# Two long attentions written out without loops, and a turn of maxima moved by two tiles

## The chip, the cores and the metric

One NeuronCore of a Trainium2 chip runs the whole program. The metric is the device time of one execution in microseconds (us). Its engines are TensorE (PE, with its weight loads shown apart as PEld), VectorE (DVE), ScalarE (ACT), GpSimd (POOL) and SyncE (SP, which here only issues DMAs).

## The reference

Eight residual stages over x, which is 8 x 512 x 128 in float32, that is 4096 tokens of 128 channels: attention, experts, attention, experts, a two-way state-space layer, experts, attention, experts. The change touches the first and the third stage. Both hold a softmax attention with 16 heads of 8 channels over sequences of 512 tokens:

```python
# stage 1 (keys and values of 8 heads, each for two query heads; no mask)
scores = jnp.einsum('bsnd,btnd->bnst', q4, k4) * scale
probs = jax.nn.softmax(scores, axis=-1)
a_dot = jnp.einsum('bnst,btnd->bsnd', probs, v4)
# stage 3 (16 heads of keys; causal)
scores = jnp.where(mask, jnp.einsum('bhqd,bhkd->bhqk', q, k) / jnp.sqrt(d), -jnp.inf)
o = jnp.einsum('bhqk,bhkd->bhqd', jax.nn.softmax(scores, axis=-1), v)
```

The rest of the two stages (projections, a compressive memory, token-parameter layers) and the other stages are the same before and after.

## The kernel before

The function `attend` serves both attentions, the second with `causal` set. NB = 8 chunks are the 8 sequences of 512 tokens; a chunk has 16 heads, and each head 4 tiles of 128 queries, so 64 tiles of scores. Four heads make a group, here called a quarter of a chunk (16 tiles).

A quarter is done twice over on PE. First `score_tile` computes the scores with the queries on the partitions (L1054, with a mask matmul L1057 in the causal call); DVE reduces each tile to its row maxima (L1180). The tiles go through three PSUM banks `sc`; `slot(i)` numbers the places, and `bank_free` makes PE wait until the place three earlier has been reduced, or copied. When a quarter's 16 tiles are reduced, GpSimd splits the negated maxima into three bf16 parts (`split`, L995 to L1003). Then PE turns them with four small matmuls against an identity into the next place of `sc` (`turn`, L1102): the turn takes a place of its own among the tiles. DVE copies the turned rows out (`copy_rows`, L1170), GpSimd stores them to DRAM and loads them back into three rows of q (L1022, L1025). After that `scores_of_keys` (L1071, mask L1074) computes the scores again with the keys on the partitions, now with the maxima already subtracted by these three rows; ACT takes the exponential (L1138), and `products` multiplies by the values (L1089). ACT evacuates each quarter's result (L1146), and SP stores it (L923).

The order is written out by hand. PE's `body(b, A, B, k)` runs over eight waves w of four steps j; each step issues one head's `scores_of_keys` of work that lies four waves back (so in the first half of a chunk it is of chunk b - 1), then two score tiles, and after j = 1 and j = 3 half of the products. A turn comes in the even waves, after j = 1, that is after the first four tiles of the next quarter. DVE copies after the first head of a quarter, in the same place. Engines meet through counting semaphores only (`scored`, `maxed`, `max_parts`, `max_turned`, `max_copied`, `max_stored`, `max_loaded`).

Chunks 0 and 1 are straight-line code on all engines; chunks 2 to 7 are three turns of a loop over two chunks (`Fori` in `steps`, L883), with waits on values computed in registers; the last half chunk is straight again. SP has its own loop (L959) over chunks 2 to 5. In each chunk SP loads q and k of the next chunk in four groups of 12 DMAs (L912, L916), two of them at the chunk's head, and v (L930).

Of the kernel before, what the change touches and what calls it, by code (L numbers as in the profile page):

```python
# [19 lines left out]
NB = 8  # L20
# [16 lines left out]
def chunk(c):  # L37
    return bass.ds(c * L, L)
# [14 lines left out]
def alone(eng, S):  # L53


    eng.sem_inc(S.passed, 1)
# [768 lines left out]
def attend(nc, S, a):  # L825
# [10 lines left out]
    with ExitStack() as ctx:  # L836
# [22 lines left out]
        block = ctx.enter_context(nc.Block())  # L859


        if a.causal:
            SPAN = [[(0, 0, L), (L, P, L - P)], [(0, 2 * P, 2 * P), (2 * P, 3 * P, P)]]
        else:
            SPAN = [[(0, 0, L), (L, 0, L)]] * 2

        def slot(i):

            return i + sum(1 for h in range(4) if i >= 16 * h + 4)

        def turn_slot(h):
            return 17 * h + 4

        TILE_AT = {slot(i): i for i in range(64)}

# [3 lines left out]
        def steps(eng, body):  # L879

            body(0, True, False, 0)
            body(1, True, True, 1)
            with eng.Fori(1, NB // 2) as i:  # L883
                for k in range(2):
                    body(2 * i + k, True, True, k)
            body(NB, False, True, 0)

        def waves(b, A, B):

            for w in range(8):  # L890
                if w < BEHIND:
                    yield w, (b - 1 if B else None), w + 8 - BEHIND, 1
                else:
                    yield w, (b if A else None), w - BEHIND, 0

        nB = call * NB

        @block.sync
        def _(sp):
            def load(b, g, k, first=False):  # L900
                if first:
                    if k == 0:
                        sp.wait_ge(s.q_ready, 4 * call + g + 1)
                        sp.wait_ge(s.k_ready, 4 * call + g + 1)
                else:

                    sp.wait_ge(s.st_done, (nB + b - 2) * 32 + 8 * g + 8)
                alone(sp, S)
                n = 4 // HK
                for i in range(3):  # L910
                    r = 3 * DH * i
                    sp.dma_start(q[k][r:r + 3 * DH, 4 * g:4 * g + 4, :],  # L912
                                 a.q_rows[4 * g:4 * g + 4, :, chunk(b)].rearrange("h r n -> r h n")
                                 ).then_inc(s.stack[k][g], 16)
                    for j in range(3):
                        sp.dma_start(kk[k][r + DH * j:r + DH * j + DH, n * g:n * g + n, :],  # L916
                                     a.k_rows[n * g:n * g + n, DH * i:DH * i + DH, chunk(b)].rearrange("h r n -> r h n")
                                     ).then_inc(s.stack[k][g], 16)

            def store(b, g):  # L920
                sp.wait_ge(s.evacuated, (nB + b) * 4 + g + 3)
                alone(sp, S)
                sp.dma_start(a.pv[bass.ds(b, 1), g].rearrange("o p n -> (o p) n"),  # L923
                             pv_sb[g % 2][:, :]).then_inc(s.pv_stored[g % 2], 16)

            def load_v(b, k, first=False):
                if not first:
                    sp.wait_ge(s.v_ready, nB + b - 1)
                alone(sp, S)
                sp.dma_start(v_in[k][:, :, :], a.v[chunk(b), :].rearrange("(t p) c -> p t c", p=P)  # L930
                             ).then_inc(s.v_loaded[k], 16)

            def body(b, A, B, k):

                first = isinstance(b, int) and b == 0
                last = isinstance(b, int) and b == NB - 1
                if A and not last:
                    for g in range(2):
                        load(b + 1, g, 1 - k, first=first)
                    load_v(b + 1, 1 - k, first=first)  # L940
                for g in range(1, 4):
                    if B:
                        store(b - 1, g)
                    if A and not last and g < 3:
                        load(b + 1, g + 1, 1 - k, first=first)
                if A:
                    store(b, 0)

            for g in range(4):
                load(0, g, 0, first=True)  # L950
            load_v(0, 0, first=True)
            for r in (ROWS, ROWS + 28):
                sp.dma_start(q[1][r:r + 28, :, :], q[0][P - 28:P, :, :]).then_inc(s.zeroed, 16)
                sp.dma_start(kk[1][r:r + 28, :, :], kk[0][P - 28:P, :, :]).then_inc(s.zeroed, 16)
            sp.wait_ge(s.zeroed, 64 * call + 64)

            body(0, True, False, 0)
            body(1, True, True, 1)
            with sp.Fori(1, NB // 2 - 1) as i:  # L959
                for k in range(2):  # L960
                    body(2 * i + k, True, True, k)
            body(NB - 2, True, True, 0)
            body(NB - 1, True, True, 1)
            body(NB, False, True, 0)
            for k in range(2):
                sp.wait_ge(s.pv_stored[k], 16 * 2 * (nB + NB))
# [64 lines left out]
        def _(pe):  # L1031
# [65 lines left out]
            def turn(b, g, at, reduced):  # L1097

                pe.wait_ge(s.max_parts, 4 * (nB + b) + g + 1)
                pe.wait_ge(s.maxed, reduced)  # L1100
                for t in range(TC):
                    last = nc.tensor.matmul(sc[0:16, at % 3, t * P:(t + 1) * P], max_part[:, t, :, :].rearrange("p i h -> p (i h)"),  # L1102
                                            S.ident_b[:, :], start=True, stop=True)
                last.then_inc(s.max_turned, 1)

            def body(b, A, B, k):
                for w, bb, wb, odd in waves(b, A, B):
                    kb = k ^ odd
                    for j in range(4):
                        if bb is not None:  # L1110
                            scores_of_keys(bb, wb, j, kb)
                        if A:
                            score_tile(b, 2 * w + j // 2, 2 * j % 4, k)
                            score_tile(b, 2 * w + j // 2, 2 * j % 4 + 1, k)
                        if j == 1 and w % 2 == 0:
                            h = w // 2
                            reduced = (nB + b) * 64 + (16 * h + 1 + 1 if A else 0) + 3
                            if h > 0 and A:
                                turn(b, h - 1, turn_slot(h), reduced)
                            elif h == 0 and B:  # L1120
                                turn(b - 1, 3, turn_slot(0), reduced)
                        if j % 2 == 1:
                            if w == BEHIND:
                                if B:
                                    products(b - 1, 7, k ^ 1, j // 2)
                            elif bb is not None:
                                products(bb, wb - 1, kb, j // 2)
# [32 lines left out]
        @block.vector  # L1160
        def _(dve):
            for g in range(4):
                n = KVH // 4
                nc.vector.memset(kk[0][64:P, n * g:n * g + n, :].bitcast(F32), TWO_ONES).then_inc(s.k_ready, 1)

            def copy_rows(b, g):
                dve.wait_ge(s.max_turned, 4 * (nB + b) + g + 1)
                if not (isinstance(b, int) and b == 0 and call == 0 and g < 2):
                    dve.wait_ge(s.max_stored, 16 * (4 * (nB + b) + g - 1))
                nc.vector.tensor_copy(max_row[g % 2][:, :], sc[0:16, turn_slot((g + 1) % 4) % 3, :]).then_inc(s.max_copied, 1)  # L1170

            def body(b, A, B, k):
                if not A:
                    copy_rows(b - 1, 3)
                    return
                for n in range(H):
                    for t in range(TC):
                        w = (t + 1) * P if a.causal else L
                        dve.wait_ge(s.scored, (nB + b) * 64 + 4 * n + t + 1)
                        nc.vector.tensor_reduce(top[:, t, n:n + 1], sc[:, slot(4 * n + t) % 3, 0:w], AX.X, ALU.max  # L1180
                                                ).then_inc(s.maxed, 1)
                    if n % 4 == 0:
                        if n > 0:
                            copy_rows(b, n // 4 - 1)
                        elif B:
                            copy_rows(b - 1, 3)

            steps(dve, body)
    if a.causal:
# [1654 lines left out]
```

## Time and profile before

| | us |
|---|---|
| median of 3 runs | 3841.3 |
| lowest and highest | 3835.31 and 3842.39 |
| the profiled execution, its own time | 3844.73 |
| its span in the profile | 3842.9 |
| first attention, from its first score tile to its last product | about 156 to 577 |
| second attention | about 1258 to 1630 |

Over the whole span PE is busy for 3287.0 us (86%), DVE for 2511.1 (65%), ACT for 1815.2 (47%) and GpSimd for 1215.3 (32%). A mean share hides what limits a stage: the rows further down are taken from the two attentions alone. In a timeline row the bracket at the end is the idle time of the engine before it, with what ended it; "issue" there means that nothing which the profile shows was waited for.

### The profile page before, as it was taken

How to read it: one execution, taken by the hardware profiler on the slowest of the kernel's cores; microseconds unless marked ns; L12 is line 12 of the kernel's file. 1: busy time of each engine (PE TensorE's matmuls, PEld its weight loads, DVE VectorE, ACT ScalarE, POOL GpSimd, SP SyncE). 2: the span in 40 equal slices, each digit the busy share in tenths (PEclk: the TensorE clock that was granted, in tenths of full speed). 3: DMA queues.
4: the chain of work that ended last, by engine and by line, in shares of the span. 5: the costliest groups of instructions: out<-in, count | busy, mean ns of one | idle time of the engine just before them, and what ended most of it. 6: DMA issues, size and time to landing. Idle time of an engine off the chain costs nothing. (4 is left out here: it accounts for less than half of the span.)

```text
span 3842.9 us, 43665 instructions
## 1 busy us (share of the span) xinstructions
PE 3287.0 (86%) x12549; PEld 1549.1 (40%) x12621; DVE 2511.1 (65%) x4198; ACT 1815.2 (47%) x2852; POOL 1215.3 (32%) x1024
## 2 busy tenths in 40 slices
PE   7799998999986698877998688878888789579999
PEld 5422224444443354443544233333333254444443
DVE  6788864443356576654443899999999944546544
ACT  4366662444444255523333677676676623212221
POOL 3211110000003222200000899999899910210000
PEclk7699998999987799968898899999899889779999
DMA  3222101000003523100001343343333310000000
GB/s 106 74 66 63 60 28 28 1 0 1 1 28 86 113 89 90 49 25 1 1 1 42 132 147 144 132 154 132 143 143 136 128 42 1 2 0 1 0 1 22
DMA packets 112301, 231.81 MB, mean 60 GB/s; under 512 B 27589, under 2 KB 82267, under 8 KB 94619
## 3 DMA queue, kind: packets, MB, share of 16 engines
q1 hardware_dynamic: 108026, 228.02, 17.9%
q0 software_dynamic: 4096, 1.59, 0.2%
q8 instruction: 91, 1.49, 0.2%
q14 instruction: 88, 0.71, 0.1%
HBM read 191.46 MB, written 34.87 MB: 59 GB/s over the span
## 5 line engine op out<-in xcount | busy, mean ns | idle before, releaser
L1180 DVE TENSOR_REDUCE a_top<-a_sc 128x1 f32<-128x512 f32 (+3 forms) x1024 | 545.1, 585 | 166.4 <-PE a_sc L1057 96.6
L2220 DVE TENSOR_TENSOR_SCAN a_g<-a_decay,a_drive 128x512 f32<-128x512 f32 x512 | 588.0, 1201 | 36.7 <-ACT a_drive L2140 36.4
L2283 POOL TENSOR_TENSOR a_g<-a_g,a_spread 128x1024 f32<-128x1024 f32 x256 | 599.6, 2359 | 29.6 <-DVE a_g L2220 29.2
L1138 ACT ACTIVATE a_prob<-a_st 128x1024 f32<-128x1024 f32 (+2 forms) x512 | 419.1, 862 | 318.0 <-PE a_st L1074 201.2
L2000 PE MATMUL a_y<-a_g,ident 128*128 128x512 f32 x1024 | 493.6, 623 | 55.6 <-POOL a_g L2283 52.4
L708 DVE TENSOR_TENSOR f_s<-f_a,f_spread 128x512 f32<-128x512 f32 x392 | 269.4, 687 | 383.0 <-PE f_y L550 171.6
L541 PE MATMUL f_hid<-h,f_w 128*128 128x512 f32 x784 | 406.1, 600 | 0.0
L550 PE MATMUL f_y<-f_s,f_w 128*128 128x512 f32 x784 | 401.8, 595 | 1.6 <-DVE f_s L708 1.6
L2000 PEld LDWEIGHTS a_y<-a_g,ident 128*128 128x128 f32 x1024 | 202.0, 202 | 343.1 <-issue 245.4
L1054 PE MATMUL a_sc<-a_k,a_q 96*128 96x512 bf16 (+3 forms) x1024 | 308.8, 357 | 35.1 <-DMA a_k<-a_k_rows 32.9
L2124 ACT ACTIVATE a_decay<-a_delta,a_capped_a 128x512 f32<-128x512 f32 x512 | 331.3, 708 | 6.6 <-DVE a_g L2220 5.9
L605 ACT ACTIVATE f_a<-f_hid,f_b,f_norms 128x512 f32<-128x512 f32 x256 | 198.7, 777 | 255.3 <-PE f_hid L541 254.1
L1071 PE MATMUL a_st<-a_q,a_k 128*128 128x512 bf16 (+1 forms) x952 | 265.9, 343 | 6.7 <-DMA a_q<-a_max_rows 2.0
L2259 POOL TENSOR_TENSOR a_pd<-a_du_s,a_spread 128x1024 f32<-128x1024 f32 x112 | 264.7, 2363 | 0.1
L2140 ACT ACTIVATE a_drive<-a_pd 128x512 f32<-128x512 f32 x224 | 131.7, 596 | 225.8 <-DVE a_g L2220 220.5
L1089 PE MATMUL a_pv<-a_prob,a_v 128*32 128x512 f32 (+3 forms) x2048 | 235.4, 525 | 0.6 <-ACT a_prob L1138 0.3
L550 PEld LDWEIGHTS f_y<-f_s,f_w 128*128 128x128 f32 x784 | 146.8, 190 | 195.5 <-issue 176.7
L623 POOL CAST f_gates_f<-f_gates_b 96x512 f32<-96x512 bf16 x24 | 14.7, 611 | 653.4 <-ACT f_gates_b L586 653.4
L605 ACT ACTIVATE f_a<-f_hid 128x512 f32<-128x512 f32 x136 | 81.2, 597 | 290.9 <-PE f_hid L538 290.8
L541 PEld LDWEIGHTS f_hid<-h,f_w 128*128 128x128 f32 x784 | 148.7, 192 | 158.5 <-issue 152.2
L756 DVE TENSOR_TENSOR f_m<-f_a,f_hid 128x512 f32<-128x512 f32 x136 | 93.6, 688 | 182.1 <-ACT f_a L605 181.7
L1071 PEld LDWEIGHTS a_st<-a_q,a_k 128*128 128x128 bf16 x1024 | 89.5, 98 | 254.7 <-ACT a_prob L1138 120.6
(379 smaller groups left out, 5058.2 us busy)
## 6 DMA issues: line engine op xcount, KB each, us to landing
a_spread<-a_bc_rows SPq DMA_DIRECT2D x128, 1024.0 KB, 4.6
a_q<-a_q_rows SPq DMA_DIRECT2D x192, 96.0 KB
a_pv_rows<-a_pv_sb SPq DMA_DIRECT2D x64, 256.0 KB, 2.1
a_k<-a_k_rows SPq DMA_DIRECT2D x288, 32.0 KB
a_k<-a_k_rows SPq DMA_DIRECT2D x288, 16.0 KB
a_num<-a_pv_rows SPq DMA_DIRECT2D x16, 256.0 KB, 3.5
a_q_rows<-p_qp SPq DMA_DIRECT2D x24, 128.0 KB
a_q_rows<-a1q_qp SPq DMA_DIRECT2D x24, 128.0 KB
```

What stands on the lines that cost most here:

```text
L541: nc.tensor.matmul(hid[:, n % 4, :], unit.w1, h[:, chunk(c)], start=True, stop=True).then_inc(f.hidden, 1)
L550: nc.tensor.matmul(y[:, :], f.units[u].w2, s[:, (n - LAG) % R, :], start=(u == 0), stop=(u == U - 1 and f.b2 is None)).then_inc(f.used, 1)
L605: nc.scalar.activation(a[:, n % R, :], hid[:, slot, :], f.func, bias=unit.bias if unit.bias is not None else 0.0, scale=unit.scale if unit ...
L708: nc.vector.tensor_tensor(s[:, n % R, :], (m if gated else a)[:, n % R, :], spread[:, k % 2, :], ALU.mult).then_inc(f.scaled, 1)
L1054: last = nc.tensor.matmul(sc[:, at % 3, 0:w], q[k][0:MAX_AT, n, t * P:(t + 1) * P], kk[k][0:MAX_AT, n // HK, 0:w], start=True, stop=not a. ...
L1071: last = nc.tensor.matmul(st[:, j % 2, col:col + wide], kk[k][:, n // HK, key:key + P], q[k][:, n, first:first + wide], start=True, stop=n ...
L1138: nc.scalar.activation(prob[w % 2][:, j, 0:width(kp)], st[:, j % 2, 0:width(kp)], ACT.Exp, scale=a.scale).then_inc(s.exp_done, 1)
L1180: nc.vector.tensor_reduce(top[:, t, n:n + 1], sc[:, slot(4 * n + t) % 3, 0:w], AX.X, ALU.max).then_inc(s.maxed, 1)
L2000: last = nc.tensor.matmul(y[:, k, :], S.ident[:, :], g[:, n % 8, k, :], start=(n == 0), stop=False)
L2124: last = nc.scalar.activation(decay[:, n % 4, k, :], delta[:, d, k, :], ACT.Exp, scale=capped_a[d][:, k, n:n + 1])
L2220: nc.vector.tensor_tensor_scan(g[:, n % 8, k, way], decay[:, n % 4, k, way], drive[:, k, way], 0.0, ALU.mult, ALU.add).then_inc(scanned, 1)
L2283: nc.gpsimd.tensor_tensor(g[:, n % 8, :, :], g[:, n % 8, :, :], spread[:, pair % 4, 2 + n % 2:3 + n % 2, :].to_broadcast([P, H2, L]), ALU. ...
```

## The change

Both loops go: `steps` calls `body` for each chunk with its number as a constant, for PE, DVE, ACT and GpSimd in both attentions, and SP does the same. In the first attention (not causal) the turn and the copy stand after six tiles of the next quarter instead of four, which is after j = 2 on PE; the place that the turn takes among the banks moves with it, and so does the tile whose reduction it waits for. In the second attention it stays after four.

```diff
+        TURN_AFTER = 4 if a.causal else 6
...
         def slot(i):
 
-            return i + sum(1 for h in range(4) if i >= 16 * h + 4)
+            return i + sum(1 for h in range(4) if i >= 16 * h + TURN_AFTER)
 
         def turn_slot(h):
-            return 17 * h + 4
+            return 17 * h + TURN_AFTER
...
         def steps(eng, body):
 
             body(0, True, False, 0)
-            body(1, True, True, 1)
-            with eng.Fori(1, NB // 2) as i:
-                for k in range(2):
-                    body(2 * i + k, True, True, k)
+            for b in range(1, NB):
+                body(b, True, True, b % 2)
             body(NB, False, True, 0)
...
             body(0, True, False, 0)
-            body(1, True, True, 1)
-            with sp.Fori(1, NB // 2 - 1) as i:
-                for k in range(2):
-                    body(2 * i + k, True, True, k)
-            body(NB - 2, True, True, 0)
-            body(NB - 1, True, True, 1)
+            for b in range(1, NB):
+                body(b, True, True, b % 2)
             body(NB, False, True, 0)
...
-                        if j == 1 and w % 2 == 0:
+                        if 2 * j + 2 == TURN_AFTER and w % 2 == 0:
                             h = w // 2
-                            reduced = (nB + b) * 64 + (16 * h + 1 + 1 if A else 0) + 3
+                            reduced = (nB + b) * 64 + (16 * h + TURN_AFTER - 3 + 1 if A else 0) + 3
...
-                    if n % 4 == 0:
-                        if n > 0:
-                            copy_rows(b, n // 4 - 1)
-                        elif B:
-                            copy_rows(b - 1, 3)
+                        if 4 * (n % 4) + t + 1 == TURN_AFTER:
+                            if n >= 4:
+                                copy_rows(b, n // 4 - 1)
+                            elif B:
+                                copy_rows(b - 1, 3)
```

## Rows read from the trace of the kernel before

**Rows 1.** Busy time by stretch, first and second attention (count in brackets).

```profile
core 0: us, PE busy (x) PEld busy (x) DVE busy (x) ACT busy (x) POOL busy (x), PEclk, DMA share, GB/s
...
152.00:577.00 425.00, 392.59 (x2136) 115.43 (x2176) 336.44 (x544) 265.22 (x288) 76.01 (x238) 0.96 0.21 60
...
1237.00:1630.00 393.00, 318.36 (x3177) 175.05 (x3207) 255.68 (x553) 186.18 (x291) 89.78 (x251) 0.91 0.34 89
```

**Rows 2.** PE's waits, 206 to 577: total us, times, longest.

```profile
PE a_sc L1102 <- POOL a_max_part L1003: 17.5, 29, 1.5
```

**Rows 3.** PE's timeline, first attention, chunk 1: start, length.

```profile
227.98 0.60 PE L1054 MATMUL a_sc<-a_k,a_q 96*128 96x512 bf16 x2
...
230.91 0.60 PE L1054 MATMUL a_sc<-a_k,a_q 96*128 96x512 bf16 x2
...
231.78 0.69 PE L1054 MATMUL a_sc<-a_k,a_q 96*128 96x512 bf16 x2
232.96 0.33 PE L1102 MATMUL a_sc<-ident_b,a_max_part 128*16 128x128 bf16 x3 [0.49 <-POOL a_max_part L1003]
...
234.58 0.60 PE L1054 MATMUL a_sc<-a_k,a_q 96*128 96x512 bf16 x2
```

**Rows 4.** PE's turns: before chunk 2, 24 later, the last.

```profile
245.41 0.33 PE L1102 MATMUL a_sc<-ident_b,a_max_part 128*16 128x128 bf16 x3 [0.49 <-POOL a_max_part L1003]
...
546.42 0.33 PE L1102 MATMUL a_sc<-ident_b,a_max_part 128*16 128x128 bf16 x3 [0.57 <-POOL a_max_part L1003]
...
558.86 0.34 PE L1102 MATMUL a_sc<-ident_b,a_max_part 128*16 128x128 bf16 x3 [1.45 <-POOL a_max_part L1003]
```

**Rows 5.** DVE's timeline over the stretch of rows 3.

```profile
231.32 2.48 DVE L1180 TENSOR_REDUCE a_top<-a_sc 128x1 f32<-128x512 f32 x4 [0.44 <-PE a_sc L1054]
233.73 0.67 DVE L1170 CAST a_max_row<-a_sc 16x512 bf16<-16x512 f32 x1
```

**Rows 6.** GpSimd's timeline, second attention: first steps of splits, one load.

```profile
1318.88 0.24 POOL L995 TENSOR_SCALAR a_max_rest<-a_top 128x16 f32<-128x16 f32 x1 [4.35 <-DVE a_top L1180]
...
1349.99 0.25 POOL L995 TENSOR_SCALAR a_max_rest<-a_top 128x16 f32<-128x16 f32 x1 [3.61 <-DVE a_top L1180]
...
1359.92 0.24 POOL L995 TENSOR_SCALAR a_max_rest<-a_top 128x16 f32<-128x16 f32 x1 [3.40 <-DVE a_top L1180]
...
1492.26 0.52 POOL L1025 DMA_DIRECT2D a_q<-a_max_rows  x1 [4.09 <-DMA a_max_rows<-a_max_row]
...
1493.56 0.25 POOL L995 TENSOR_SCALAR a_max_rest<-a_top 128x16 f32<-128x16 f32 x1 [0.16 <-issue]
...
1507.72 0.24 POOL L995 TENSOR_SCALAR a_max_rest<-a_top 128x16 f32<-128x16 f32 x1 [3.37 <-DVE a_top L1180]
...
1612.35 0.24 POOL L995 TENSOR_SCALAR a_max_rest<-a_top 128x16 f32<-128x16 f32 x1 [3.36 <-DVE a_top L1180]
```

**Rows 7.** PE's weight loads, second attention, heads of chunks 4 and 6.

```profile
1443.17 0.10 PEld L1071 LDWEIGHTS a_st<-a_q,a_k 128*128 128x128 bf16 x1 [3.39 <-issue]
...
1530.90 0.11 PEld L1071 LDWEIGHTS a_st<-a_q,a_k 128*128 128x128 bf16 x1 [4.26 <-issue]
```

**Rows 8.** All DMA queues, 360 to 466: packets, MB, share of 16 engines.

```profile
q1 hardware_dynamic: 7518, 6.55, 20.4%
q0 software_dynamic: 576, 0.22, 1.0%
```

**Rows 9.** GpSimd's timeline, first attention: store and load in chunk 1, one load later.

```profile
234.96 0.59 POOL L1022 DMA_DIRECT2D a_max_rows<-a_max_row  x1 [2.06 <-DVE a_max_row L1170]
237.25 0.52 POOL L1025 DMA_DIRECT2D a_q<-a_max_rows  x1 [1.69 <-DMA a_max_rows<-a_max_row]
...
263.59 0.52 POOL L1025 DMA_DIRECT2D a_q<-a_max_rows  x1 [3.13 <-DMA a_max_rows<-a_max_row]
```

**Rows 10.** Line L1025, 206 to 577, its DMAs.

```profile
DMA to landing us min/median/max: 2.0/2.0/2.9
```

**Rows 11.** DMA queues, 1440 to 1443.5.

```profile
q8 instruction: 1, 0.02, 2.0%
```

**Rows 12.** DMA queues, 206 to 256.

```profile
q8 instruction: 2, 0.03, 0.3%
```

## The prediction, made before the changed kernel was run

> **What bounds the kernel now.** The page's shares mix eight stages, so I went to the two attentions alone. The busy time by stretch [rows 1] gives the first attention 425 us, with TensorE (PE) busy for 392.6 of them, and the second 393 us, with PE busy for 318.4; VectorE (DVE) is behind PE in both. So PE sets the pace, and the question is what holds PE up.
>
> First attention. Among PE's waits [rows 2] one line stands out: the turn of the maxima (L1102) waits 29 times for GpSimd's last part (L1003), 17.5 us in all. PE's timeline over one quarter of a chunk (16 tiles of scores, one turn) shows the place [rows 3]. I call four tiles with their matmuls for the keys and their products a half-wave. An undisturbed one takes 230.91 - 227.98 = 2.93 us; the one with the turn takes 234.58 - 230.91 = 3.67. So a quarter in straight-line code (chunk 1) is 3 x 2.93 + 3.67 = 12.46 us. In the looped chunks 2 to 7 it is (546.42 - 245.41) / 24 = 12.54 [rows 4].
>
> Why is an undisturbed half-wave 2.93? DVE begins a reduction 0.41 us after its tile's matmul began (231.32 against 230.91); a reduction lasts 0.68, and four in a row take 2.48, so they start 0.60 apart [rows 3, 5]. There are three score banks, so the fourth tile waits for the first reduction, which ends 0.41 + 0.68 = 1.09 after the half-wave's start. The last pair of tiles (231.78, 0.69 us for the two where an undelayed pair takes 0.60) puts the fourth tile at 1.18, 0.09 behind that release. From the fourth tile to the next half-wave it is then 2.93 - 1.18 = 1.75. PE and DVE are coupled: without the wait the fourth tile would begin 0.09 sooner.
>
> Second attention. GpSimd's timeline marks the quarters, by the first step of each split [rows 6]. One that nothing holds up is 1359.92 - 1349.99 = 9.93 us. The straight-line chunk 1 takes 1359.92 - 1318.88 = 41.04, 1.32 more than four of those. The looped chunks 2 to 7 take 1612.35 - 1359.92 = 252.43 for 24 quarters, 14.1 more than 24 x 9.93. PE's weight loads show two of the places [rows 7]: 3.39 and 4.26 us without a releaser at 1443.17 and 1530.90, where PE's loop goes back (chunks 4 and 6 begin there).
>
> **The change part by part.** *The turn, first attention.* The same instructions move: four weight loads and matmuls on PE, one DVE copy, two DMAs on GpSimd's queue. Count from tile 4's matmul. Tiles 4 and 5 begin at 0 and 0.22, the turn at 0.44. GpSimd's parts are ready 2.05 after the quarter's start (232.96 - 230.91), and the turn now comes 2.93 + 0.44 = 3.37 after it: the wait for L1003 is gone, with 1.3 us to spare. Its bank is tile 3's, reduced long before, so the turn's new wait for DVE is met. But it takes a bank inside the half-wave, and each later tile moves on by one: tile 6 now needs reduction 4 (ends 1.09, so begins at 1.18), and tile 7 needs reduction 5 (ends 1.01 + 0.68 = 1.69, so begins at 1.78, where a fourth tile began at 1.18). The next half-wave begins at 1.78 + 1.75 = 3.53. The turn thus costs 3.53 - 2.93 = 0.60 a quarter where it cost 0.74 in straight-line code and 0.82 in the loop: most of the wait for GpSimd comes back as a wait for DVE. The copy stands between reductions 5 and 6 on DVE, from 1.61 to 2.28, and reductions 6 and 7 queue behind it; tiles 9 and 10, which need those two, come at 3.75 and 4.40, after their ends at 2.89 and 3.49. Nothing further is late, and the new quarter is 3 x 2.93 + 3.53 = 12.32.
>
> *No loops, first attention.* The 0.08 by which a looped quarter is longer than a straight-line one goes with the wait at the turn, and is in the 12.32. The going back itself costs nothing here: the DMA queues from 360 to 466, with the loop's return at about 456 among it, show no queue of kind instruction at all [rows 8], so PE's two-chunk body stays where it is once read. Sum: 24 looped quarters x 0.22 = 5.3; four straight-line ones x 0.14 = 0.6; at the end, where no tiles are left and the turn waits 1.45 at 558.86 [rows 4], a set of products (1.0 us) now fills that wait: 1.0. Together 6.9 us. Bounds: 0, if something that I don't see paces the quarter; 17.5, if the turn costs only its own four matmuls, 0.22 (24 x 0.60 + 4 x 0.52 + 1.0).
>
> *What hangs on the turn.* The rows go to DRAM and back into q before the next quarter's first matmul for the keys. Copy at 1.61, its store issued 1.23 later (234.96 - 233.73), the load 2.29 after that, 0.52 to issue, 2.0 to land [rows 5, 9, 10]: landed 7.65 after tile 4. It is wanted at 3.53 + 2 x 2.93 - 0.44 = 8.95. The slack is 1.3 us, where it was 3.2. At the head of a chunk SP's loads share the DMA engines: there the store's wait was 3.13 instead of 1.69, and the slowest load took 2.9 [rows 9, 10]. Both at once are 2.3 more, a stall of 1.0 us in each of seven chunks, 7 us. I take nothing: the store also comes 1.8 us later, towards the end of those loads.
>
> *No loops, second attention.* The turn stays. What goes is the return: from 1440 to 1443.5 a page of code is read on q8 [rows 11] while PE stands still. The written-out chunks 2 to 6 should each look like chunk 1, whose code is straight already on every engine: 41.04, which has a wait for the rows of maxima in it. Chunk 7 has no loads beside it: 39.72. Together 5 x 41.04 + 39.72 = 244.9 where it was 252.4: 7.5 us won. Bounds: with no such waits 238.3, 14.1 won; with the worst quarter of the trace in each of five chunks (1507.72 - 1493.56 = 14.16, 4.2 too long, behind a load that was itself issued only after 4.09 us of waiting for its store [rows 6]) 259.3, 6.9 lost.
>
> The Trainium skill (Runtime: NRT & Kernel Launch, section Instruction fetch mechanics) says that a taken branch whose target lies outside a two-page window forces a fetch of the target before execution goes on. The second attention agrees [rows 7, 11]; the first doesn't [rows 8].
>
> *Code.* Four more chunks of code an engine are read from DRAM in the first attention. In its straight-line chunk 1 two pages came on q8 [rows 12], and that chunk's quarters are the shorter ones. Nothing.
>
> Sum: 6.9 + 7.5 = 14.4 us. The profiled execution's own 3844.7 becomes 3830.3; it lies 3.4 above the median of the runs, so for the median I say 3841.3 - 14.4 = 3827.
>
> **The rivals.** (a) *The second attention keeps its waits*: the store and load of the maxima fall among SP's loads in every chunk as in chunk 5. For it: the waits there differ from chunk to chunk. Against it: chunk 1. Nothing won there is 3834; the range 3831 to 3838. (b) *More is won*: DVE isn't late for tile 7, or loads and maxima part. Up to 17.5 + 14.1 = 31.6; 3810 to 3821. (c) *The move does nothing*, because the coupling with DVE costs the turn what the wait cost, and the second attention wins 2 at most: 3836 to 3841. (d) *Slower: the rows of maxima come late*, at the first matmul for the keys of each quarter (L1071). If the chain from turn to landing is more than the slack of 1.3 us longer than the plain rows give, PE waits for the difference 30 times. It decides at 1.3 + 14.4 / 30 = 1.8 us; at the 2.3 above, 30 us lost, 15.6 net, 3857. Against it: the median landing is also the shortest [rows 10]. (e) *Slower: reading code.* Two pages in each of four more chunks, at 3.4 us of standstill a page as at the return, are 27, net 3854. Against it: straight-line chunks show none. (f) *The returns cost PE in the first attention too*, where each hides in the cadence: two pauses of 3.4 won beside the rest, 21.2 in all, 3820. Against it: no page is read there [rows 8]. The skill's rule on branches, above, would have it so.
>
> **How the numbers follow.** Forecast (gain 9 to 20) 0.56, (a) 0.16, (b) 0.08, (c) 0.08, (d) 0.06, (e) 0.04, (f) 0.02. A measurement of this kernel tells about 0.2%, 7.7 us, from no change. Faster: the forecast, (b), (f), half of (a): 0.74. Same: the other half of (a), (c): 0.16. Slower: (d), (e): 0.10. The range 3812 to 3838 leaves out (d), (e), half of (c) and the far end of (b).
>
> **What would show it.** Turns in the first attention 12.32 apart, L1003 gone from PE's long waits, and a seventh tile that waits for DVE; no wait of L1071 for a_q; no pauses without releaser at the chunk heads of the second attention, and its chunks 41 us long. I am wrong if turns stand 12.5 or 11.9 apart, if PE waits for the rows of maxima, or if the second attention's waits for DMA grow by what the returns gave.

## The result, and the profile after

| | before | changed |
|---|---|---|
| median of 6 runs each, us | 3840.76 | 3822.0 |
| lowest and highest | 3835.31 and 3848.64 | 3814.69 and 3826.12 |
| ratio, 95% interval | 1 | 0.9953 (0.9942 to 0.9965) |
| span of the profiled execution | 3842.9 | 3824.3 |

The change made the kernel 0.47% faster, about 18 us; 3827 was forecast, in a range of 3812 to 3838.

A stage can be told more closely than the whole. I take an attention from the start of its first score matmul to the end of its last product, in the profiled execution. The first attention went from 421.7 to 413.7 us, the second from 370.3 to 362.8. The stretch between them stood still (681.1 in both), and the rest behind them nearly so (2214.2 and 2213.4). Of the 18.6 us of span that leaves 2.3 ahead of the first score matmul (155.62 before, 153.33 after), in code that the change doesn't touch; over all profiles of this study that start lies between 151.6 and 156.3, so I put it down to chance.

PE's timeline of the changed kernel, one quarter of chunk 1 of the first attention, which answers to [rows 3]:

```profile
228.26 0.60 PE L1049 MATMUL a_sc<-a_k,a_q 96*128 96x512 bf16 x2
...
231.18 0.60 PE L1049 MATMUL a_sc<-a_k,a_q 96*128 96x512 bf16 x2
231.71 0.39 PE L1097 MATMUL a_sc<-ident_b,a_max_part 128*16 128x128 bf16 x4
232.03 0.61 PE L1066 MATMUL a_st<-a_q,a_k 128*128 128x512 bf16 x2
232.48 0.86 PE L1049 MATMUL a_sc<-a_k,a_q 96*128 96x512 bf16 x2
...
234.71 0.60 PE L1049 MATMUL a_sc<-a_k,a_q 96*128 96x512 bf16 x2
```

The turn (now L1097) begins 0.53 after tile 4 (0.44 was worked out), with no bracket behind it: no wait is listed. Its half-wave is 234.71 - 231.18 = 3.53 us, as it was worked out. The wait has moved into tiles 6 and 7: 0.86 us for the two, where an undelayed pair takes 0.60 and an ordinary delayed one 0.69. It is too short to be listed as idle time, since PE's matmuls overlap. DVE over the same stretch, against [rows 5]:

```profile
231.60 1.29 DVE L1175 TENSOR_REDUCE a_top<-a_sc 128x1 f32<-128x512 f32 x2 [0.44 <-PE a_sc L1049]
232.81 0.67 DVE L1165 CAST a_max_row<-a_sc 16x512 bf16<-16x512 f32 x1
233.41 1.27 DVE L1175 TENSOR_REDUCE a_top<-a_sc 128x1 f32<-128x512 f32 x2
```

The copy stands between the two pairs of reductions, begins 1.63 after tile 4 and delays nothing behind it. PE's waits of the changed kernel, 206 to 577, their only entry, against [rows 2], and two of its turns, 24 quarters apart, against [rows 4]:

```profile
PE a_pv L1084 <- ACT a_prob L1133: 0.3, 1, 0.3
```

```profile
207.11 0.39 PE L1097 MATMUL a_sc<-ident_b,a_max_part 128*16 128x128 bf16 x4
...
502.35 0.39 PE L1097 MATMUL a_sc<-ident_b,a_max_part 128*16 128x128 bf16 x4
```

The 17.5 us behind L1003 are gone, from 206 on no matmul for the keys waits for its rows of maxima, and a quarter is (502.35 - 207.11) / 24 = 12.30 us. Ahead of 206, while the pipeline fills, two of them do wait; in the kernel before it was one, for 2.0 us. The changed kernel, 150 to 206:

```profile
PE a_st L1066 <- DMA a_q<-a_max_rows: 3.3, 2, 2.7
```

Second attention: GpSimd's first steps of splits in the changed kernel, which answer to [rows 6], with one of its loads of the maxima:

```profile
1308.53 0.25 POOL L990 TENSOR_SCALAR a_max_rest<-a_top 128x16 f32<-128x16 f32 x1 [3.81 <-DVE a_top L1175]
1317.25 0.52 POOL L1020 DMA_DIRECT2D a_q<-a_max_rows  x1 [4.54 <-DMA a_max_rows<-a_max_row]
...
1331.90 0.24 POOL L990 TENSOR_SCALAR a_max_rest<-a_top 128x16 f32<-128x16 f32 x1 [4.05 <-DVE a_top L1175]
1341.84 0.25 POOL L990 TENSOR_SCALAR a_max_rest<-a_top 128x16 f32<-128x16 f32 x1 [2.98 <-DVE a_top L1175]
...
1351.77 0.24 POOL L990 TENSOR_SCALAR a_max_rest<-a_top 128x16 f32<-128x16 f32 x1 [3.38 <-DVE a_top L1175]
...
1594.52 0.25 POOL L990 TENSOR_SCALAR a_max_rest<-a_top 128x16 f32<-128x16 f32 x1 [3.20 <-DVE a_top L1175]
```

Chunks 2 to 7 take 1594.52 - 1351.77 = 242.8 us where they took 252.4. Chunk 1, whose code is the same in both kernels, takes 1351.77 - 1308.53 = 43.2 where it took 41.0: at its head the load of the maxima was issued only after 4.54 us of waiting for the store, and the quarter that ends at 1331.90 is long. From the same point (the last split of chunk 0) to the last one, 286.0 us stand against 293.5: 7.5 won. PE's waits there, changed kernel, 1310 to 1610, the longest:

```profile
PE a_st L1066 <- DMA a_q<-a_max_rows: 9.3, 10, 2.3
PE a_sc L1097 <- POOL a_max_part L998: 6.7, 19, 0.9
```

No weight load stands idle without a releaser for longer than 0.8 us, where [rows 7] had 3.39 and 4.26.

### The profile page after: what moved, and what is told of

It is laid out like the page before. It is cut to its first block and busy times, and to the rows that moved or that the text cites. A ratio compares the mean times of both kernels' runs of the same rounds, so it can differ in the third digit from the quotient of the medians.

```text
span 3824.3 us, 40285 instructions
## 1 busy us (share of the span) xinstructions
PE 3296.7 (86%) x12621; PEld 1542.0 (40%) x12621; DVE 2508.0 (66%) x4198; ACT 1819.5 (48%) x2852; POOL 1215.8 (32%) x1024
## 5 line engine op out<-in xcount | busy, mean ns | idle before, releaser
L1066 PE MATMUL a_st<-a_q,a_k 128*128 128x512 bf16 (+3 forms) x1024 | 282.7, 345 | 24.9 <-DMA a_q<-a_max_rows 23.1
```

The source lines that it names most:

```text
L1066: last = nc.tensor.matmul(st[:, j % 2, col:col + wide], kk[k][:, n // HK, key:key + P], q[k][:, n, first:first + wide], start=True, stop=n ...
```

## The experiments

Each edit is against the changed kernel; ratios are to the kernel before, run beside it. Lengths of the attentions and their plain quarters are from the one profile of each kernel, in us. The column "chunks 1 to 7" is the part of the second attention from the last split of chunk 0 to the last split of all: the loop, or what was written out for it, and chunk 1.

| kernel | ratio (95%) | first | its quarter | second | chunks 1 to 7 | its quarter |
|---|---|---|---|---|---|---|
| before | 1 | 421.7 | 12.54 | 370.3 | 293.5 | 10.00 |
| changed | 0.9953 (0.9942 to 0.9965) | 413.7 | 12.30 | 362.8 | 286.0 | 9.93 |
| loops kept, turn moved | 0.9982 (0.9970 to 0.9994) | 414.0 | 12.30 | 368.8 | 297.2 | 10.00 |
| straight, turn after four | 0.9951 (0.9934 to 0.9968) | 419.8 | 12.46 | 357.9 | 286.8 | 9.93 |
| turn behind products | 0.9910 (0.9891 to 0.9930) | 402.5 | 11.91 | 361.7 | 288.3 | 9.93 |
| turn after eight | 1.0029 (1.0014 to 1.0044) | 434.9 | 12.25 | 357.4 | 284.6 | 9.92 |
| loads spread | 0.9930 (0.9913 to 0.9947) | 413.8 | 12.30 | 355.9 | 285.0 | 9.93 |
| PE alone looped | 0.9974 (0.9960 to 0.9989) | 414.1 | 12.30 | 370.4 | 293.9 | 10.00 |
| PE alone straight | 0.9960 (0.9946 to 0.9974) | 413.2 | 12.30 | 355.3 | 285.0 | 9.93 |
| behind products, both | 0.9909 (0.9887 to 0.9931) | 403.0 | 11.91 | 354.1 | 277.4 | 9.54 |
| the same, loads spread | 0.9894 (0.9878 to 0.9911) | 403.0 | 11.91 | 349.3 | 276.1 | 9.54 |
| changed, again | 0.9949 (0.9931 to 0.9968) | 414.2 | 12.30 | 365.5 | 291.1 | 9.93 |

The second attention's length also holds the stretch up to the last split of chunk 0, whose code is the same in nearly all of these kernels: there it takes 60.5 us before, 60.4 in the changed kernel, and between 54.0 and 60.8 over all. What the loops do is therefore read from the column of chunks 1 to 7.

My theory: the first attention gains because the turn gives up a wait for GpSimd, whose parts are ready 2.05 us after the quarter's start, for a shorter one for DVE; the second gains because PE's loop no longer goes back. Rivals: the loops cost in the first too; the turn's place matters only for the wait for GpSimd; other engines' loops count.

**Loops kept, turn moved.** SP's loop comes back in the same way.

```diff
             body(0, True, False, 0)
-            for b in range(1, NB):
-                body(b, True, True, b % 2)
+            body(1, True, True, 1)
+            with eng.Fori(1, NB // 2) as i:
+                for k in range(2):
+                    body(2 * i + k, True, True, k)
             body(NB, False, True, 0)
```

> Loops kept in both attentions, the turn of the first after six tiles. By the coupling with DVE the turn costs 0.60 us a quarter whatever the code's form, since GpSimd's lateness in the loop (0.08) no longer shows: quarters of 12.30 to 12.32 in the first attention, about 8 us less than before; the second attention unchanged, with its pauses at the loop's returns (about 3.4 and 4.3 us). Total about 8 us below before, ratio 0.998. Rival, that the loop's own instructions cost time in the first attention: quarters of 12.38 or more and 5 us or less.

The quarters are 12.30 in straight-line and looped code, and through the loop's returns. With the turn here the loop costs nothing in the first attention; the rival falls. The second attention kept its long weight-load waits at the chunk heads.

**Straight, turn after four.**

```diff
-        TURN_AFTER = 4 if a.causal else 6
+        TURN_AFTER = 4
```

> No loops, the turn after four tiles in both. First attention: quarters of 12.46 throughout, 2 us less than before, PE waiting for GpSimd's L998 about 0.49 us at each turn. Second attention: as in the changed kernel, no pause at chunks 4 and 6, some 7.5 us less than before. Total 9.5 us below before, ratio 0.9975. Rival, that the whole gain comes from the loops: ratio 0.9953 as in the changed kernel.

First attention: 12.46 throughout and 1.9 us less than before, as expected; so with the turn after four the loops did cost these 0.08 a quarter, through the wait for GpSimd. PE's waits in it, 206 to 577:

```profile
PE a_sc L1097 <- POOL a_max_part L998: 15.6, 29, 1.5
```

The whole missed: 0.9951 where 0.9975 was expected. The second attention was 12.4 shorter than before instead of 7.5, and the untouched stages 4 us shorter. Of the 12.4, 5.7 lie ahead of the last split of chunk 0, in code that is the same in both kernels, and 6.7 behind it. So by whole times the changed kernel can't be told from this one; by stages the move is worth 419.8 - 413.7 = 6.1 us.

**Turn behind products.** The call of `turn` goes back to j = 1, but below the products of that step instead of above them, in the first attention.

```diff
+        LATE = not a.causal
...
-                        if 2 * j + 2 == TURN_AFTER and w % 2 == 0:
+                        if not LATE and 2 * j + 2 == TURN_AFTER and w % 2 == 0:
...
                         if j % 2 == 1:
                             if w == BEHIND:
...
+                        if LATE and 2 * j + 2 == TURN_AFTER and w % 2 == 0:
```

> The changed kernel, but in the first attention the turn stands after four tiles again and behind the products that follow them instead of ahead of them. If it is the coupling of tiles and reductions through three banks that makes the turn cost 0.60, the products hide both the wait for GpSimd (ready 2.05 after the quarter's start, turn now at 2.49) and the wait for the reduction, and the turn costs its own 0.22: quarters of 11.94, 0.36 less in each of 31, 11 us below the changed kernel, ratio to before about 0.992. Rival, that DVE's copy costs the pipeline its place wherever it stands: quarters of 12.3 and no difference from the changed kernel.

PE's timeline in this kernel:

```profile
226.25 0.60 PE L1051 MATMUL a_sc<-a_k,a_q 96*128 96x512 bf16 x2
...
227.74 1.06 PE L1086 MATMUL a_pv<-a_prob,a_v 128*32 128x512 f32 x8
228.62 0.39 PE L1099 MATMUL a_sc<-ident_b,a_max_part 128*16 128x128 bf16 x4
...
229.38 0.60 PE L1051 MATMUL a_sc<-a_k,a_q 96*128 96x512 bf16 x2
```

The half-wave with the turn is 229.38 - 226.25 = 3.13, 0.20 over a plain one: the turn costs its own matmuls, and the copy nothing. The first attention is 11.2 us shorter than in the changed kernel. This shows that the 0.60 came from the coupling through the banks; the rival that the copy takes its place anywhere falls.

**Turn after eight.**

```diff
-        TURN_AFTER = 4 if a.causal else 6
+        TURN_AFTER = 4 if a.causal else 8
```

> The changed kernel with the turn of the first attention after eight tiles. By the coupling the turn then waits for the reduction of the second tile only (1.78) and the half-wave is 3.40, a quarter 12.17. But the rows of maxima land at 8.85 after tile 4 and are wanted at 8.82, so the slack is gone: no wait to 0.3 us in plain quarters, 1 to 2 us at the heads of chunks, PE's L1066 waiting for a_q. Between 4 us faster and 8 us slower than the changed kernel. Rival, that only the wait for GpSimd ever mattered: quarters of 11.94 and no waits for a_q.

Plain quarters are 12.25, so the place is better for PE (12.17 was expected; a wait of 0.30 for DVE stands ahead of each turn), but the first attention is 21 us longer. PE's waits in it, 206 to 588:

```profile
PE a_st L1066 <- DMA a_q<-a_max_rows: 16.4, 12, 2.7
PE a_sc L1097 <- DVE a_top L1175: 8.3, 28, 0.3
```

In its plain quarters the rows land 0.2 us or less ahead of their use. So a store or load of the maxima that lands late stops PE, in 12 quarters here and not at chunk heads alone; the cost was far above what I expected. This is rival (d) of the prediction, one step further along: the changed kernel's slack (1.8 us in plain quarters, see below) is what keeps it away.

**Loads spread.** In the second attention three of the four groups of loads stand behind a store each, one at the chunk's head.

```diff
+                later = a.causal and B
                 if A and not last:
-                    for g in range(2):
+                    for g in range(1 if later else 2):
...
-                    if A and not last and g < 3:
-                        load(b + 1, g + 1, 1 - k, first=first)
+                    if A and not last:
+                        if later:
+                            load(b + 1, g, 1 - k, first=first)
+                        elif g < 3:
+                            load(b + 1, g + 1, 1 - k, first=first)
```

> The changed kernel, but in the second attention, from chunk 1 on, only one group of 12 loads stands at a chunk's head; the other three come behind the three stores that follow. If SP's loads at the head are what delays the rows of maxima, the long quarters there (0.3 to 3.5 us over 9.93 in the changed kernel's chunks 1 to 6, 7.9 in all) shrink to 0.5 or less each, and the second attention falls from 362 to 356 to 358 us. Rival, that the rows are late of themselves there: the long quarters stay, 362 us.

It missed: 6.9 us of long quarters are left in chunks 1 to 7, of 7.9. The stores of the maxima wait less often at chunk heads, but the loads' landing, here from 1300 to 1600, has become slower (median 2.4 in the changed kernel over the same stretch):

```profile
DMA to landing us min/median/max: 2.0/3.2/5.1
```

It looks as if the rows met SP's loads at another place, but no run shows which. That the length of 355.9 comes close to the expected one is luck: 5.8 of the 6.9 us by which it is shorter than the changed kernel's lie ahead of the last split of chunk 0, where kernels without this edit differ as much. It lies inside the spread of straight kernels, so no gain is shown.

**PE alone looped, and PE alone straight**, second attention. The first kernel sets a flag for PE, the second for GpSimd, ACT and DVE, where SP keeps its loop of before as well.

```diff
-        def steps(eng, body):
+        def steps(eng, body, looped=False):
...
+            if not looped:
+                for b in range(1, NB):
+                    body(b, True, True, b % 2)
+                body(NB, False, True, 0)
+                return
+            body(1, True, True, 1)
+            with eng.Fori(1, NB // 2) as i:
...
-            steps(pe, body)
+            steps(pe, body, a.causal)
```

> The changed kernel, but PE alone keeps its loop in the second attention; all other engines are written out. If the pauses at the heads of chunks 4 and 6 are PE's, from reading its own code after the return, both come back: quarters of 12 to 15 us there, the second attention 5 to 7 us longer than in the changed kernel (367 to 369 us), a page on q8 in each pause. Rival, that SP's, ACT's or DVE's loop was behind them: no long quarter at chunks 4 and 6 beyond those of the changed kernel, 362 us.

> The changed kernel, but in the second attention only PE is written out; SP, GpSimd, ACT and DVE keep their loops there. If PE's return and PE's looped form are the whole cost, plain quarters are 9.93, chunks 4 and 6 begin without a pause and the second attention takes 357 to 362 us, as with all engines straight. Rival, that the other engines' loops cost something of their own: quarters of 10.0 or a length of 366 us or more.

With PE alone looped the long quarters at chunks 4 and 6 are back (14.22 and 14.24 us), the plain ones 10.00, the length 370.4. PE's weight loads at chunk 4, and the code read in the 3.7 us before that:

```profile
1435.68 0.10 PEld L1073 LDWEIGHTS a_st<-a_q,a_k 128*128 128x128 bf16 x1 [3.73 <-issue]
```

```profile
q8 instruction: 1, 0.02, 1.6%
```

With PE alone straight there is none of it. GpSimd's last split of chunk 0 and its last of all in that kernel:

```profile
1299.09 0.25 POOL L1005 TENSOR_SCALAR a_max_rest<-a_top 128x16 f32<-128x16 f32 x1 [4.40 <-DVE a_top L1190]
...
1584.05 0.25 POOL L1005 TENSOR_SCALAR a_max_rest<-a_top 128x16 f32<-128x16 f32 x1 [3.50 <-DVE a_top L1190]
```

Chunks 1 to 7 take 285.0 us, as with all engines straight; the length of 355.3 is below the expected 357 because the stretch ahead of them took 54.0 instead of 60.5. No cost of the other engines' loops shows: PE's loop accounts for the pauses and the 0.07 a quarter alike. What q8 carries is PE's code: in the whole span the profile's page counts 93 packets on it in the changed kernel, 93 with all other engines looped and 99 with PE alone looped.

**Behind products, both**, and **the same, loads spread**: the edit of the turn behind products for both attentions, then with that of the spread loads too.

```diff
-        LATE = not a.causal
+        LATE = True
```

> The turn behind the products in both attentions, no loops. First attention: quarters of 11.91 as in the run before it. Second: the products there are shorter (128 to 512 columns), so the wait for GpSimd of up to 0.34 at a turn is hidden at least in part; if PE is what paces its quarter of 9.93, it falls to 9.6 to 9.8, 4 to 9 us in all. Rival, that DVE or the exponentials pace it there: 9.93 as before, no gain.

> The turn behind the products in both attentions and the spread loads of the second. The sum of the parts: first attention 402.5 us, second 348 to 358, so 15 to 22 us below the changed kernel, ratio to before 0.989 to 0.991. Rival, that the spread loads meet the rows of maxima at another place: the second attention at 362 or more.

The second attention's plain quarter falls to 9.54, a little under what I expected, so PE paces it too. GpSimd's first steps of two splits, turn behind products in both:

```profile
1334.94 0.24 POOL L992 TENSOR_SCALAR a_max_rest<-a_top 128x16 f32<-128x16 f32 x1 [3.15 <-DVE a_top L1184]
...
1344.48 0.25 POOL L992 TENSOR_SCALAR a_max_rest<-a_top 128x16 f32<-128x16 f32 x1 [1.09 <-DVE a_top L1184]
```

Both kernels beat the changed one; the second, at 0.9894, has the lowest ratio of the study, about 41 us below the kernel before. What the spread loads add is not clear of the interval, and by whole times neither can be told from the turn behind products in the first attention alone (0.9910).

**Changed, again.**

> The changed kernel, unaltered, once more. First attention 413 to 414 us and quarters of 12.30; second attention between 357 and 363 us, as the waits for the rows of maxima at chunk heads fall. If the second attention takes 366 us or more, the 8 us won there in the first profile were one execution's luck.

The first attention repeats to 0.6 us. The second, 365.5, is above what I expected and just under the mark that I had set: the heads of chunks 3 and 4 took 2.3 and 5.5 us too long. Six profiles with PE straight and the loads and the turn of the second attention as they were give 355.3 to 365.5, three with PE looped 368.8 to 370.4. In chunks 1 to 7 alone they give 284.6 to 291.1 (mean 287.0) and 293.5 to 297.2 (mean 294.9). So writing PE out wins some 8 us there on the mean, and between 2 and 13 from one execution to another; the first profile's 7.5 is near that mean, but no constant.

## Why the prediction was right or wrong

*The turn.* Right: the half-wave with the turn to the hundredth (3.53), the quarter 12.30 against 12.32, the wait for L1003 gone, the seventh tile late for DVE. The first attention won 8.0 us, where 6.9 were summed. The 24 looped quarters give 24 x 0.24 = 5.8 of it and the first two chunks 0.7; the term that was short is the end, where the stretch from the last tile to the last product fell from 22.2 to 20.7 us and 1.0 was put down.

*The rows of maxima.* Right that the slack holds, but not on its size. The 2.0 us of [rows 10] count from the start of the load's issue, and the working added the 0.52 of that issue once more. Without it the rows land at 7.13 and the slack is 8.95 - 7.13 = 1.8 us, which is what plain quarters of the changed kernel have. The expectation for the turn after eight took over the same 0.52. From chunk 1 on the store is no longer delayed at chunk heads, as was argued, but some loads take longer to land (line L1020, 206 to 577):

```profile
DMA to landing us min/median/max: 2.0/2.1/3.4
```

So the least slack there is 0.4 us. In two other profiles with this code in the first attention, those with PE alone looped and PE alone straight, one quarter took 0.1 us more, with no slack left. That it is close was shown by the turn after eight.

*No loops, first attention.* Right that the return costs nothing there: the kernel with loops and the moved turn has the same quarter. Rival (f) falls. PE's code is read on q8 in blocks of 16 KB: five of them in the kernel before from 252 to 466, which has the first round of the loop and more, but nine from 1443 to 1530.9, one round of the second attention's loop.

```profile
q8 instruction: 5, 0.08, 0.2%
```

```profile
q8 instruction: 9, 0.15, 0.7%
```

A loop of some five blocks (80 KB) stays and its return reads nothing. One whose round reads nine (144 KB, some of it perhaps read ahead past the return) doesn't stay, and each return reads its target again. The Trainium skill (Runtime: NRT & Kernel Launch, section Instruction fetch mechanics) has the rule that a taken branch whose target lies outside a two-page window forces a fetch. The second loop agrees with it, the first doesn't. The same section gives PE an instruction memory of 128 KiB. The two loops are compatible with that, but no run here varied a loop's size to find the border.

*Code.* Right that reading more of it costs nothing: from 206 to 577 no weight load of the changed kernel stands idle without a releaser for longer than 0.8 us. Rival (e) falls.

*No loops, second attention.* The pauses went, and PE's loop was their cause. The sum, 7.5, was met from split to split, but not by its terms: the step that failed is taking chunk 1 as constant at 41.04 and as the pattern for the others. It took 43.2 in the same code (39.7 when the changed kernel was run again), and the chunks 2 to 6 that I put at 41.04 each took 40.6 on the mean, between 39.8 and 41.6 in one profile. The waits at chunk heads are scattered, and that the first profile gave 7.5 was partly luck; run again it gave 2.4.

*The whole.* 14.4 forecast, 18.8 by the medians, 13 to 22 by the interval. Of the 18.6 in the profile 15.5 lie in the two attentions, 2.3 ahead of them and 0.8 behind, in code that didn't change.

What stays open: which of SP's transfers delay the maxima's store and load in the second attention, since spreading them left 6.9 of the 7.9 us of long quarters; and why the stretch up to the last split of chunk 0 varies by some 6 us.

## What to carry to other kernels

When work that takes a place in a ring of buffers is moved away from a late producer, work out the ring again at the new place: here most of the gain came back as a wait for the other engine, and putting the turn behind long work that needs no bank won nearly three times as much (419.8 - 402.5 = 17.3 us) as moving it by two tiles (6.1). Each move that brings a producer closer to its consumer spends slack, and where the last microsecond of it goes, every slow DMA shows. A loop whose code stays resident cost PE nothing at its returns here; look in the queue of kind instruction for whether it does.

## What the runs showed of the hardware that was not expected

The same instructions, run again, differ most in the second attention, where PE waits for rows of maxima that come by DMA: its length spans 10 us over the six kernels with PE straight and nothing else altered there, while the first spans 1.0 us over the six kernels with the turn after six. The untouched stages between and behind the attentions took 2888 to 2901 us together over the twelve profiles, so a change of a few microseconds is read from its stage, not from the whole.
